# A recommendation tower on one core: a thirteenth one-hot table, a split twelfth, and a separate order for each engine

## What was changed

Feature 23 becomes the thirteenth one-hot table, but for tiles 2 and 3 alone; for tiles 0 and 1 it is still gathered, so the gathers are 58 and not 60. The twelfth table (feature 24) is looked up for tiles 0 and 1 in the first phase, and for tiles 2 and 3 later. Both late lookups go through the banks of `emb_ps`, between the dots of tiles 0 and 1. The shared list is gone: each engine has its own order, and the six warm-up matmuls ahead of the last fold are gone.

```diff
-ONEHOT = [0, 1, 2, 5, 8, 16, 18, 20, 21, 26, 25, 24]
+ONEHOT = [0, 1, 2, 5, 8, 16, 18, 20, 21, 26, 25, 24, 23]
+EARLY = NO - 1
+HALF_TILES = TILES // 2
+HALF = HALF_TILES * P
+LATE = [EARLY - 1, EARLY]
+LATE_BASE = [0, CHUNKS[LATE[0]]]
+GATHERED = [f for f in range(NF) if f not in ONEHOT] + ONEHOT[EARLY:]
...
+def early_tiles(o):
+    return TILES if o != LATE[0] else HALF_TILES
...
+        def late_onehot(i, c):
+            n = LATE_BASE[i] + c
+            at = n // ONEHOT_CHUNKS * HALF
+            return onehot[0:TP, n % ONEHOT_CHUNKS, at:at + HALF]
...
+            def lookup_late(i):
+                o, n = LATE[i], emb_use["late", i]
+                wait_copied(n - 2)
+                pe.wait_ge(hi_made, parts_through(o))
+                pe.wait_ge(lo_made, parts_through(o))
+                for c in range(CHUNKS[o]):
+                    pe.wait_ge(late_onehot_made, LATE_BASE[i] + c + 1)
+                    nc.tensor.matmul(emb_ps[:, n % 2, 0:HALF], hi_rows(o, c), late_onehot(i, c),
+                                     start=(c == 0), stop=False)
+                    mm = nc.tensor.matmul(emb_ps[:, n % 2, 0:HALF], lo_rows(o, c), late_onehot(i, c),
+                                          start=False, stop=(c == CHUNKS[o] - 1))
+                mm.then_inc(turned, 1)
...
 dots_fill:
-                    pe.wait_ge(lookup_copied, NO)
+                    pe.wait_ge(lookup_copied, EARLY)
                     wait_copied(emb_use["turn", t, GROUPS - 1])
+                    if t >= HALF_TILES:
+                        wait_copied(emb_use["late", 1])
```

More of the change, by code:

```diff
@@ L26 @@
 BASE = [sum(CHUNKS[:o]) for o in range(len(ONEHOT) + 1)]
-GATHERED = [f for f in range(NF) if f not in ONEHOT]
-SLOT_FEATURE = GATHERED + ONEHOT
-NG, NO = len(GATHERED), len(ONEHOT)
+NO = len(ONEHOT)
+EARLY = NO - 1
[4 more added lines that the diff above has]
+GATHERED = [f for f in range(NF) if f not in ONEHOT] + ONEHOT[EARLY:]
+NG = len(GATHERED)
+SLOT_FEATURE = GATHERED + ONEHOT[:EARLY]
+SLOT = {o: NG + o if o < EARLY else NG - 1 for o in range(NO)}
 HALVED = 2
@@ L43 @@
 BANK_QUADS = QUADS // 2
[L46 to L53, removed]
+BESIDE_LOOKUP = {4: ["turn.0.0", "turn.0.1"], 6: ["turn.0.2", "turn.0.3"], 9: ["turn.1.0", "turn.1.1"]}
+EMB_USES = """
+turn.0.0 turn.0.1 turn.0.2 turn.0.3 turn.1.0 turn.1.1
+turn.1.2 turn.1.3 late.0 late.1 turn.2.0 fold.0 turn.2.1 turn.2.2 turn.2.3 fold.1 turn.3.0 turn.3.1 fold.2 turn.3.2 turn.3.3 fold.3
 """
@@ L60, in step, with beside, group_slots @@
     return (name, *(int(a) for a in at))
[L63 to L74, removed]
+def beside(o):
+    return [step(text)[1:] for text in BESIDE_LOOKUP.get(o, [])]
+def group_slots(t, g):
+    return range(4 * g, min(4 * g + 4, NG if t < HALF_TILES else NG - 1))
+def early_tiles(o):
+    return TILES if o != LATE[0] else HALF_TILES
 def table_parts(o):
@@ L176, in dlrm_tower @@
         onehot_used = sem("onehot_used")
+        late_onehot_made = sem("late_onehot_made")
         lookup_copied = sem("lookup_copied")
@@ L179, in dlrm_tower @@
         turn_copied = sem("turn_copied")
-        dots_filled = sem("dots_filled")
+        dots_filled = [sem(f"dots{t}_filled") for t in range(TILES)]
         dots_turned = sem("dots_turned")
@@ L198, in dlrm_tower @@
         y_out = sem("y_out")
-        order = step_order()
-        emb_steps = [s for s in order if s[0] in ("turn", "fold")]
+        emb_steps = [step(text) for text in EMB_USES.split()]
         emb_use = {step: n for n, step in enumerate(emb_steps)}
@@ L218, in lookup_ps @@
         def lookup_ps(o):
-            return dots_ps[:, o % 4, :]
+            return dots_ps[:, o % 4, 0:early_tiles(o) * P]
+        def late_onehot(i, c):
+            n = LATE_BASE[i] + c
+            at = n // ONEHOT_CHUNKS * HALF
+            return onehot[0:TP, n % ONEHOT_CHUNKS, at:at + HALF]
         def fold_ps(t, k):
@@ L339, in _ @@
                 for g in range(GROUPS):
-                    for slot in group_slots(g):
+                    for slot in group_slots(t, g):
                         at = t * NF + SLOT_FEATURE[slot]
@@ L381, in lookup @@
                         rows_c = lo_rows(o, c)
-                    mm = nc.tensor.matmul(bank, rows_c, onehot[0:TP, (BASE[o] + c) % ONEHOT_CHUNKS, :],
+                    mm = nc.tensor.matmul(bank, rows_c, onehot[0:TP, (BASE[o] + c) % ONEHOT_CHUNKS, 0:early_tiles(o) * P],
                                           start=(n == 0), stop=(n == len(steps) - 1))
@@ L392, in wait_copied @@
                 else:
-                    pe.wait_ge(turn_copied, sum(s[0] == "turn" for s in emb_steps[0:n + 1]))
+                    pe.wait_ge(turn_copied, sum(s[0] != "fold" for s in emb_steps[0:n + 1]))
             def turn(t, g):
@@ L400, in turn @@
                 bank = emb_ps[:, n % 2, :]
-                pe.wait_ge(rows_in[t][g], 16 * len(group_slots(g)))
-                for i, slot in enumerate(group_slots(g)):
+                pe.wait_ge(rows_in[t][g], 16 * len(group_slots(t, g)))
+                for i, slot in enumerate(group_slots(t, g)):
                     mm = nc.tensor.transpose(bank[:, i * P:(i + 1) * P],
@@ L419, in dots_fill @@
                                               start=True, stop=True)
-                mm.then_inc(dots_filled, 1)
+                mm.then_inc(dots_filled[t], 1)
             def turn_fold(t):
@@ L496, in _ @@
             warm_up(WARM_START[1])
[L497 to L523, removed]
+            for o in range(EARLY):
+                if o + 2 < SPREAD:
+                    spread_ids(o + 2)
+                lookup(o)
+                for t, g in beside(o):
+                    turn(t, g)
@@ new lines, in _ @@
+            turn(1, 2)
+            dots_fill(0, 0)
+            dots_fill(0, 1)
+            turn(1, 3)
+            dots_fill(0, 2)
+            lookup_late(0)
+            dots_fill(0, 3)
+            dots_fill(1, 0)
+            lookup_late(1)
+            turn(2, 0)
+            dots_fill(1, 1)
+            turn_fold(0)
+            turn(2, 1)
+            layer1(0, 0)
+            dots_fill(1, 2)
+            turn(2, 2)
+            layer1(0, 1)
+            turn(2, 3)
+            dots_fill(1, 3)
@@ new lines, in _ @@
+            layer2(0, 0)
+            dots_fill(2, 0)
+            turn_fold(1)
+            layer2(0, 1)
+            layer1(1, 0)
+            dots_fill(2, 1)
+            turn(3, 0)
+            dots_fill(2, 2)
+            layer1(1, 1)
+            dots_fill(2, 3)
+            layer2(1, 0)
+            turn(3, 1)
+            layer2(1, 1)
+            turn_fold(2)
+            turn(3, 2)
+            layer1(2, 0)
+            turn(3, 3)
+            dots_fill(3, 0)
+            dots_fill(3, 1)
@@ L525, in _ @@
+            layer1(2, 1)
+            dots_fill(3, 2)
+            dots_fill(3, 3)
+            layer2(2, 0)
+            layer2(2, 1)
+            turn_fold(3)
+            turn_sums()
+            layer1(3, 0)
+            layer1(3, 1)
+            layer2_last(0)
+            layer2_last(1)
+            layer3_last()
         @block.scalar
@@ L554, in copy_lookup @@
                 act.wait_ge(onehot_used, BASE[o + 1])
-                nc.scalar.copy(emb_t[:, :, :, :, NG + o].rearrange("d t i j -> d t j i"),
+                nc.scalar.copy(emb_t[:, 0:early_tiles(o), :, :, SLOT[o]].rearrange("d t i j -> d t j i"),
                                lookup_ps(o).rearrange("d (t j i) -> d t j i", j=4, i=QUADS)
@@ L559, in copy_turned @@
             def copy_turned(t, g):
-                use, n = emb_use["turn", t, g], len(group_slots(g))
+                use, n = emb_use["turn", t, g], len(group_slots(t, g))
                 act.wait_ge(turned, use + 1)
@@ L563, in copy_turned, with copy_late @@
                                emb_ps[:, use % 2, 0:n * P].rearrange("d (s j i) -> d j i s", s=n, j=4)
+                               ).then_inc(turn_copied, 1)
+            def copy_late(i):
+                use = emb_use["late", i]
+                act.wait_ge(turned, use + 1)
+                nc.scalar.copy(emb_t[:, HALF_TILES:TILES, :, :, SLOT[LATE[i]]].rearrange("d t i j -> d t j i"),
+                               emb_ps[:, use % 2, 0:HALF].rearrange("d (t j i) -> d t j i", j=4, i=QUADS)
                                ).then_inc(turn_copied, 1)
@@ L605, in _ @@
                 split_table(o)
[L606 to L626, removed]
+            for o in range(EARLY):
+                if o + 2 < NO:
+                    shift_ids(o + 2)
+                copy_lookup(o)
+                if o + SPLIT < NO:
+                    split_table(o + SPLIT)
+                for t, g in beside(o):
+                    copy_turned(t, g)
+            copy_turned(1, 2)
+            copy_turned(1, 3)
+            copy_late(0)
+            lower(0)
+            copy_late(1)
+            copy_turned(2, 0)
+            copy_turned(2, 1)
+            copy_turned(2, 2)
+            layer1(0)
+            copy_turned(2, 3)
```

(64 more changed lines are left out.)

## What the kernel has to compute

```python
e = jnp.stack([tbl_f[ids[:, f]] for f in range(27)], axis=1)   # (512, 27, 128), f32 tables of 1000 to 125000 rows
z = jnp.einsum('bfd,bgd->bfg', e, e)[:, tril_i, tril_j]        # 351 pairs per sample
h = jnp.concatenate([z, dense_ctx], axis=1)                    # (512, 367)
h = jnp.maximum(h @ W_top1 + b_top1, 0.0)                      # 512 wide
h = jnp.maximum(h @ W_top2 + b_top2, 0.0)                      # 256 wide
y = h @ W_top3                                                 # (512, 1)
```

## Where the time went without the edit

| what | value |
|---|---|
| median of 3 runs | 117.88 us (116.47 to 119.93) |
| the profiled execution's own time, and its span | 117.5 us, 115.7 us |
| PE busy | 99.3 us (86%), 1459 instructions |
| DVE busy | 64.2 us (55%) |
| ACT busy | 48.3 us (42%) |
| POOL busy (the gathers) | 67.1 us (58%) |
| mean granted TensorE clock | 0.971 of full |

### Profiler output for the unedited kernel

How to read it: one execution, slowest core, us unless ns; L and a number is a source line. 1 busy time by engine, 2 the same in 40 slices (tenths; PEclk the granted TensorE clock), 3 DMA queues, 4 the chain that set the end, 5 groups by cost and what they waited for, 6 DMA issues and landing times.

```text
span 115.7 us, 3372 instructions
## 1 busy us (share of the span) xinstructions
PE 99.3 (86%) x1459; PEld 82.1 (71%) x1459; DVE 64.2 (55%) x154; ACT 48.3 (42%) x71; POOL 67.1 (58%) x70
## 2 busy tenths in 40 slices
PE   4999999999999999999595569947999388866893
PEld 3577888888888888888384459827978188656790
DVE  2499999999999999997000422442204412024320
ACT  4719766697779778703330300250120503302022
POOL 3777777787877778777777777776770000000000
PEclk9999999999999999999999999998599967999999
DMA  2999999999999211101211211211221000000000
GB/s 77 288 297 396 385 378 380 392 340 308 349 307 223 81 48 48 45 23 51 67 51 47 71 48 51 68 51 45 64 55 28 6 0 0 0 6 6 0 0 0
DMA packets 6926, 14.69 MB, mean 127 GB/s; under 512 B 1978, under 2 KB 2750, under 8 KB 6912
## 3 DMA queue, kind: packets, MB, share of 16 engines
q1 hardware_dynamic: 4848, 10.50, 27.5%
q0 software_dynamic: 1920, 3.94, 11.3%
q10 hardware_dynamic: 144, 0.06, 0.2%
HBM read 14.48 MB, written 0.00 MB: 125 GB/s over the span
## 4 chain that ended last, share of the span: by engine, by line
PE 84%; issue 5%; ACT 5%; DVE 3%; DMA 1%; DVEq 0%; ACTq 0%
PE dots_ps L382 42%; PE dots_ps L417 10%; PE emb_ps L403 6%; PE layer_s_ps L462 5%; PE layer_v_ps L451 5%; PE layer_s_ps L451 5%; PE dots_ps L451 3%; PE dots_ps L351 2%; ACT emb_t L562 2%; PE emb_ps L432 2%; DMA ids_row<-in_ids_oh 1%; PE layer_v_ps L359 1%; DVE feat_t L676 1%; ACT emb_t L555 1%; PE layer_v_ps L476 1%
## 5 line engine op out<-in xcount | busy, mean ns | idle before, releaser
L342 POOL DMA_INDIRECT rows<-in_tbl,ids_sb x60 | 65.6, 1093 | 19.0 <-issue 17.8
L382 PE MATMUL dots_ps<-onehot,table_hi 125*128 125x512 f32 x100 | 39.1, 413 | 0.0
L382 PE MATMUL dots_ps<-onehot,table_lo 125*128 125x512 f32 x100 | 38.3, 405 | 0.0
L649 DVE TENSOR_SCALAR onehot<-ids_rel 125x512 fp32r<-125x512 f32 x100 | 36.6, 433 | 1.6 <-ACT ids_rel L550 1.6
L382 PEld LDWEIGHTS dots_ps<-onehot,table_hi 125*128 125x128 f32 x100 | 19.8, 199 | 4.6 <-ACT table_hi L535 0.4
L382 PEld LDWEIGHTS dots_ps<-onehot,table_lo 125*128 125x128 f32 x100 | 19.8, 198 | 4.3
L555 ACT COPY emb_t<-dots_ps 128x512 f32<-128x512 f32 x12 | 13.8, 1154 | 15.6 <-PE dots_ps L382 15.6
L562 ACT COPY emb_t<-emb_ps 128x512 f32<-128x512 f32 (+1 forms) x16 | 9.7, 651 | 25.0 <-PE emb_ps L403 25.0
L417 PE MATMUL dots_ps<-emb_t 128*27 128x27 f32 x1024 | 12.7, 193 | 6.0 <-issue 4.6
L417 PEld LDWEIGHTS dots_ps<-emb_t 128*27 128x27 f32 x1024 | 10.6, 104 | 9.3 <-issue 6.9
L639 DVE TENSOR_TENSOR table_lo<-table,table_hi 125x1024 fp32r<-125x1024 f32 (+2 forms) x14 | 15.3, 1095 | 0.0
(11 more groups left out here) (50 smaller groups left out, 48.6 us busy)
## 6 DMA issues: line engine op xcount, KB each, us to landing
table<-in_tbl SPq DMA_DIRECT2D x9, 512.0 KB, 9.1
ids_all<-in_ids_oh SPq DMA_DIRECT2D x9, 256.0 KB, 8.0
table<-in_tbl SPq DMA_DIRECT2D x2, 640.0 KB, 6.4
w_sb<-in_w SPq DMA_DIRECT2D x2, 512.0 KB
rows<-in_tbl,ids_sb POOLq DMA_INDIRECT x60, 4.5
table<-in_tbl SPq DMA_DIRECT2D x2, 256.0 KB, 2.8
w_sb<-in_w SPq DMA_DIRECT2D x1, 222.0 KB
w_sb<-in_w SPq DMA_DIRECT2D x1, 128.0 KB
```

The lines of the kernel that those rows point to most:

```text
L342: nc.gpsimd.indirect_dma_start(rows[:, t % ROW_TILES, slot, :], None, tables[SLOT_FEATURE[slot]], bass.IndirectOffsetOnAxis(ap=ids_sb[:, a ...
L382: mm = nc.tensor.matmul(bank, rows_c, onehot[0:TP, (BASE[o] + c) % ONEHOT_CHUNKS, :], start=(n == 0), stop=(n == len(steps) - 1))
L649: nc.vector.tensor_single_scalar(onehot[0:TP, n % ONEHOT_CHUNKS, :], ids_rel[0:TP, o % 2, :], float(c), op=ALU.is_equal).then_inc(onehot_m ...
```

## Measured

Change in run time: -8.7%.

The changed kernel takes 106.8 us in the median of 4 runs (106.55 to 107.06), the kernel before 117.27 us beside it. The ratio is 0.913, with a 95% interval of 0.905 to 0.921; it leaves out runs more than 1.5% above the fastest of their kernel. The profiled execution took 106.72 us, with a span of 105.0 us.

A forecast was written before the change was run, and what follows sets the result against it. PE was taken as the limit, with holes: 6.5 - 1 + 1.5 - 1.2 = 5.8 us gained, less 1.7 net added work, is 4.1; with 0.2 for the clock, 4.3 us. Predicted 113.6 us, range 111.0 to 116.8.

The forecast's parts named there:

- The clock: Second phase: granted clock below full in a few stretches; with fewer holes more may be granted, counted as 0.2 us.
- Waits for folds, for their copies and for the second layer's input: PE from 60 us on: 6.5 us of waits, to fall to about 1 as other work goes behind each spread.
- Pauses among the dots that nothing releases: PE from 60 us on: three pauses, 4.6 us; late lookups between the dots should give about 1.5 back.
- Added lookups: PE: 60 half-wide matmuls (0.14 us each, 8.4) for 20 wide ones (0.24 each, 4.9), 3.5 us more.
- The fear that the weight load would set the pace: Lookups: half-wide matmul costs as much as a wide one, 7 to 9 us more, about 120.5 us; slower given 0.09.
- The sums' turn ahead of the last first layer: PE, last first layer: this turn waits for VectorE's second layer behind the fold's copies, losing about 1.2 us.
- The gathers: PE's waits from 60 us on: no gather is among them, so the two gathers saved count for nothing.

## Review

### Why the prediction had the direction right and the size wrong

I had forecast 113.6 us, 4.3 us less; it is 106.8, 10.5 us less and below the range. The main cause of the gain is the new order of PE's steps: with the order alone, and the tables of before, the kernel took 107.69 us, while the tables alone, in the old order, took 116.37 us beside 117.43. The order acts twice. It closes holes in PE's work, and with fewer holes TensorE's clock falls less: it was full in all 4 runs of the changed kernel, and at 0.984 in 3 of 4 with the order alone, where it was about 0.97 or less in 17 of 20 runs of the kernel before.

- **The clock was the step that failed.** I had put the lowered clock down as 0.2 us, "may be granted more". It was worth 3.3 to 3.5: the kernel before took 113.75 us in its one run with full clock and 117.27 in the median beside the changed kernel; its runs went up to 120.88 us at a clock of 0.928. Its trace shows it too: after a fold wait the clock stands at 0.50 of full, and 12 passes of the first layer take 2.42 us instead of 1.58. At two such places the same steps take 3.3 us less, in all, in a variant of the kernel whose clock was full there. A mean of 0.971 over a span of 115.7 us already says it: 0.029 of 115.7 is 3.4 us, and it fell into stretches where PE was busy. I had the number in the table and didn't multiply it.
- **Waits for folds, for their copies and for the second layer's input:** forecast to fall from 6.5 us to about 1. They are 0.8 us. Right. When two of the folds were put back in front of the work that covers them, waits of 1.73 and 2.04 us returned and the kernel took 110.09 us (108.10 and 108.44 in the two runs with full clock).
- **Pauses among the dots that nothing releases:** I expected 1.5 of 4.6 us back; it was 3.2. The three pauses of before went by two ways. With the tables alone only the one among the last dots was left (2.3 us), so what removed two is most likely the late lookups, which stand between the dots of tiles 0 and 1, where these two were. With the order alone these two were there (0.9 and 1.8 us), and the last one, 2.0 us before, was 0.3. The Trainium skill, "Runtime: NRT & Kernel Launch", "Instruction fetch mechanics", says that the sequencer brings its instructions in by its own DMA queue, block by block, mostly hidden. The traces agree on the queue and the blocks (packets of 16 KB), but not on the hiding: 15 pauses in the seven traces of the two kernels and five variants end 1.2 to 1.6 us behind the end of such a packet. All but one come where dots start every 12 ns or so (64 in 0.74 us), so PE uses up its instructions fast; a lookup matmul starts every 120 ns. No run changed the fetch, so the cause is read from the traces and not shown by an experiment.
- **A hole I didn't see:** the first dots waited 1.17 us for ScalarE's copy of the last lookup. My list of waits began at 60 us, and this one ended at 57.8. It is 0.28 us now, 0.9 us less: a turn stands between (with the order alone the wait was 0.73 us), and the last lookup is half as wide.
- **Added lookups:** forecast 0.14 us for a half-wide matmul and 0.24 for a wide one, 3.5 us net. Measured are 0.12 and 0.227: 60 x 0.12 less 20 x 0.227 is 2.7 us. The fear that the weight load would set the pace wasn't borne out; a half-wide matmul takes about half as long.
- **The sums' turn ahead of the last first layer:** forecast to cost 1.2 us; PE waits 1.4 for it. Right.
- **The gathers:** I had said that the two saved count for nothing. In the old order that may hold, but with the holes closed PE reaches the last turns when their rows land, and waits 1.0 us for rows. With the two gathers put back the kernel took 109.26 us, 2.5 us more. That is not what the table change earns: without it, by the order alone, the kernel took 107.69 us, so table and split together are worth 0.9 us, as the saved gathers are paid for with 2.7 us of lookups.

The forecast was short by 6.2 us. The clock is 3.3 of them, the pauses 1.7, the hole that I didn't see 0.9, the lookups 0.8 and other waits 0.5; the wait for rows (1.0) and the sums (0.2) go the other way, which makes 6.0. With the right term for the clock alone the forecast would have been about 110.5 us, still too high.

The sum of the traces closes nearly: PE's waits behind its start fell from 12.6 to 4.9 us, 7.7; the work grew by 2.7 and shrank by 0.3 (two transposes) and 1.5 (warm-ups), together 0.9 more. That leaves 6.8 us, and the clock's 3.3 to 3.5 makes 10.1 to 10.3 of the 10.5 measured. Which hole makes the clock fall in the kernel before is only partly settled: in its trace it fell behind two fold waits; with warm-ups put into these waits it fell behind the pauses among the dots, and the kernel took 118.07 us.

### What to carry to other kernels

A mean granted clock below 1 is time on the path when it falls into busy stretches and TensorE sets the time there: multiply what is missing to 1 by the span before anything else, and look at which passes of the same kind are longer than their fellows. Holes in TensorE's work cost twice here, and the work that covers a serial chain of other engines (here 2 us from the dots to the fold) should stand behind each such chain. When the holes are closed, ask which engine comes next: here the last gather had been issued 14 us ahead of its use, and afterwards PE waits for it. And a pause without a releaser is worth a look at the instruction packets in the trace: a long run of tiny matmuls may outrun them, and with longer matmuls put in between two such pauses were gone here.

### What the runs showed of the hardware

Runs of the kernel before differ by 5.6 us on one chip (115.24 to 120.88) and by 6.7 us on another (113.75 to 120.42), and the granted clock goes with it: from full clock down, each 0.015 of it adds about 1.5 us. The Trainium skill, "TensorE: Matmul & The Clock Gate", "What's actually happening", says that the watch over the engine's activity runs free of the kernel's start; by that rule the same holes would lead to a fall in one run and to none in another, and the clocks of 0.928 to 1.00 agree. A kernel with few holes was steady as well as fast: the 4 runs of the changed kernel lie within 0.5 us.

With the order alone the clock of 0.984 cost nothing that can be seen (107.64 to 107.89, against 107.61 us in the run at 1.00). In the profiled run the fall lies behind the pause that ends at 66.15, well ahead of the last gathers, and these take it up: the last turn starts 0.66 us behind the end of the last gather's packets (88.19 to 88.85), where in the changed kernel a turn that waits for them starts 0.48 us behind (86.67 to 87.15). So by estimate PE could have been only 0.2 us earlier with a full clock.

The 16 KB packets of instructions take about 1 us each, and PE went on 1.2 to 1.6 us behind them wherever it had run out (15 times in seven traces). The first two pauses lie 127 matmul records apart in each of the three kernels that have them (before, with the order alone, and with the warm-ups).
